# Graph network with seven edge passes on one core: wider index copies, the rescaling of running sums moved to ScalarE, and another order of convolution flips and row weighing

**Profiler page.** The page is one execution under the profiler, slowest core; times in us unless marked ns, Lnnn a source line. Parts: engine busy times, 40 slices in busy tenths (PEclk is TensorE's granted clock), DMA queues, the critical chain, the costliest instruction groups (busy, mean ns, idle before and its releaser), DMA issues. The chain is left out here.

```text
span 13873.3 us, 209115 instructions
## 1 busy us (share of the span) xinstructions
PE 8685.8 (63%) x52858; PEld 7028.6 (51%) x52859; DVE 10723.6 (77%) x16335; ACT 2809.5 (20%) x4518; POOL 6951.8 (50%) x7719
## 2 busy tenths in 40 slices
PE   4663577767778678773566636773666665666664
PEld 3552255553566446553555524552555554555554
DVE  7666479964899559985888867998677877677777
ACT  0110222223222232220444412221000000000000
POOL 3774057730777227760777706773344443344442
PEclk8555788878788788886888856665788888788887
DMA  4335754437444464451555612222233333333333
GB/s 179 113 112 131 266 165 105 104 53 295 112 105 104 113 260 106 105 93 28 141 147 145 141 23 51 54 54 23 86 96 92 93 95 69 95 93 93 95 93 65
DMA packets 720170, 1523.50 MB, mean 110 GB/s; under 512 B 364796, under 2 KB 416585, under 8 KB 680627
## 3 DMA queue, kind: packets, MB, share of 16 engines
q0 software_dynamic: 306624, 795.04, 24.1%
q1 hardware_dynamic: 413427, 727.07, 15.4%
HBM read 1050.48 MB, written 471.10 MB: 110 GB/s over the span
## 5 line engine op out<-in xcount | busy, mean ns | idle before, releaser
L967 POOL DMA_INDIRECT h<-table,edges_ring x3984 | 3785.5, 950 | 1291.0 <-issue 1161.1
L1146 PE MATMUL bank<-h,edges_onehot 128*128 128x260 f32 (+1 forms) x7968 | 2150.6, 431 | 717.6 <-DVE acc L1307 396.4
L1146 PEld LDWEIGHTS bank<-h,edges_onehot 128*128 128x128 f32 x7968 | 1693.8, 263 | 1130.2 <-DVE acc L1307 458.7
L1241 DVE TENSOR_TENSOR_SCAN bank<-edges_fresh,edges_top,bank 4x1024 f32<-4x1024 bf16 x660 | 1542.0, 2336 | 426.8 <-PE bank L1121 426.8
L967 POOL DMA_INDIRECT edges_rows<-table,edges_ring x1512 | 1492.3, 987 | 465.0 <-issue 415.7
L1121 PE MATMUL bank<-ident,edges_score 128*4 128x128 f32 x5280 | 1017.2, 358 | 953.1 <-DVE edges_score L1271 797.3
L1248 DVE TENSOR_TENSOR_SCAN edges_top<-edges_fresh,bank 4x1024 f32<-4x1024 bf16 x660 | 1497.0, 2268 | 0.2
L956 POOL COPY edges_ring<-src_idx 128x8 uint32 (+1 forms) x440 | 90.7, 207 | 2759.4 <-PE bank L1146 1356.4
L1121 PEld LDWEIGHTS bank<-ident,edges_score 128*4 128x4 f32 x5280 | 495.9, 104 | 1266.9 <-DVE edges_score L1271 841.9
L1307 DVE TENSOR_TENSOR acc<-acc,bank 128x260 f32 (+1 forms) x2640 | 919.8, 348 | 206.1 <-DVE acc L1297 59.8
L2010 POOL DMA_INDIRECT rec<-dst,slots x782 | 797.1, 1019 | 433.6 <-issue 433.2
(11 more groups left out here) (345 smaller groups left out, 16680.7 us busy)
## 6 DMA issues: line engine op xcount, KB each, us to landing
table<-x SPq DMA_DIRECT2D x154, 1040.0 KB, 7.9
edge_score<-edge_feat SPq DMA_DIRECT2D x220, 512.0 KB, 3.7
table<-h SPq DMA_DIRECT2D x77, 1040.0 KB, 7.9
table<-source_typed_rows SPq DMA_DIRECT2D x63, 1040.0 KB, 8.1
h<-table,edges_ring POOLq DMA_INDIRECT x3984
edge_feat<-edge_score SPq DMA_DIRECT2D x110, 512.0 KB, 3.0
dst_row<-dst_rows SPq DMA_DIRECT2D x71, 704.0 KB, 4.2
buf<-rec SPq DMA_DIRECT2D x44, 840.0 KB, 5.2
```

What stands on the lines that cost most here:

```text
L967: pool.indirect_dma_start(out=rows[s % R][:, j, :], out_offset=None, in_=table, in_offset=bass.IndirectOffsetOnAxis(ap=ring[:, s * ST + j: ...
L1146: ins = pe.matmul(sum_b[k % 3], onehot[s][:, j, :], rows[s][:, j, A0:W], start=j == k * GT, stop=j == (k + 1) * GT - 1)
L1241: v.tensor_tensor_scan(score_b[0:HEADS, :], fresh[s][:, 0:SLOTS_SB], score_b[0:HEADS, :], top[1 - s][:, SLOTS_SB - 1:SLOTS_SB], ALU.add, A ...
```

**Timings so far.**

| | before |
|---|---|
| median of 3 runs | 13878.64 us (13873.74 to 13880.02) |
| time of the profiled execution | 13875.03 us |
| its span in the profile | 13873.3 us |
| TensorE matmuls busy | 8685.8 us, 63% |
| TensorE weight loads busy | 7028.6 us, 51% |
| VectorE busy | 10723.6 us, 77% |
| ScalarE busy | 2809.5 us, 20% |
| GpSimd busy | 6951.8 us, 50% |
| mean granted TensorE clock | 0.778 of full speed |

**Computes.**

```python
# layers 0, 1, 2 of the first network ("plain" passes), and the third network ("scored")
e = leaky_relu(el[src] + er[dst], 0.2)          # 4 heads; scored: plus a term from edge features
m = segment_max(e, dst)
ex = exp(e - m[dst])
denom = segment_sum(ex, dst)
h_gat = segment_sum((ex / denom[dst])[:, :, None] * z[src], dst)
h_rel = segment_sum(ht[src, etype], dst)        # plain passes only

# the two convolutions of the fourth network ("convolution" passes)
k_j, v_j = k[src] + e, v[src] + e               # e = (edge_attr @ We), 4 heads of 32
alpha = einsum('ehc,ehc->eh', q[dst], k_j) / sqrt(32)
expa = exp(alpha - segment_max(alpha, dst)[dst])
out = segment_sum(expa / (segment_sum(expa, dst)[dst] + 1e-16) * v_j, dst)
```

**Patch.** Indices are copied into the ring for eight superblocks at once instead of one, the ring holds sixteen superblocks instead of eight, and the rolled loop of the gathers runs over sixteen superblocks instead of eight. The copy is now waited for where it is issued. The factor of the rescaling and the rescaling itself move from VectorE (two instructions at the start of the sums) to ScalarE (one for the factor, four for the heads, behind the weights of the same superblock). VectorE reads two of its four bin numbers ahead of the first sum and two behind the second scan. In the convolution passes TensorE flips the one-hot matrices ahead of the sums of the first three groups, reads the bin numbers behind those sums, and spreads the first half ahead of the fourth group's sum; VectorE weighs the rows behind the scores, makes the next one-hot matrices behind the first half of the convolution, and reads the places for them from SBUF instead of PSUM. In the plain and scored passes TensorE's and VectorE's orders stay but for the rescaling and the bin numbers.

```diff
--- before.py
+++ after.py
@@ -950,32 +950,33 @@
 
 def gather_rows(pool, g, table, index, ring, rows, ring_kept, sums_made, gathered):
 
-    R, TURN = len(rows), 2 * RING
-
-    def fetch(u, s):
-        pool.tensor_copy(ring[:, s * ST:(s + 1) * ST], index[:, tiles_of(u)]).then_inc(ring_kept, 1)
-
-    def one(q, s, more=True):
+    R, TURN, HALF = len(rows), 4 * RING, 2 * RING
+
+    def fetch(q, half):
+        turn, wide = q * 2 + half, HALF * ST
+        if isinstance(turn, int):
+            wide = min(wide, NTILES - turn * wide)
+        pool.tensor_copy(ring[:, half * HALF * ST:half * HALF * ST + wide],
+                         index[:, bass.ds(turn * (HALF * ST), wide)]).then_inc(ring_kept, 1)
+        pool.wait_ge(ring_kept, turn + 1)
+
+    def one(q, s):
         u = q * TURN + s
         hold(pool, sums_made, GPS * (u - R + 1))
-        park(pool)
-        if more:
-            fetch(u + 1, (s + 1) % TURN)
-        pool.wait_ge(ring_kept, u + 1)
+        if s % HALF == 0:
+            fetch(q, s // HALF)
         park(pool)
         for j in range(ST):
             pool.indirect_dma_start(out=rows[s % R][:, j, :], out_offset=None, in_=table,
                                     in_offset=bass.IndirectOffsetOnAxis(ap=ring[:, s * ST + j:s * ST + j + 1], axis=0)
                                     ).then_inc(gathered[s % R], 16)
-    fetch(0, 0)
     for s in range(TURN):
         one(0, s)
     with pool.Fori(1, NSUPER // TURN) as q:
         for s in range(TURN):
             one(q, s)
-    left = NSUPER % TURN
-    for s in range(left):
-        one(NSUPER // TURN, s, more=s < left - 1)
+    for s in range(NSUPER % TURN):
+        one(NSUPER // TURN, s)
 
 
 def attention_edges(g, name, table, index, scored_edges=False, conv=None):
@@ -991,7 +992,7 @@
         spare = g.h[:, :, :].rearrange("p b c -> p (b c)")
         rows = [spare[:, s * ST * W:(s + 1) * ST * W].rearrange("p (t c) -> p t c", c=W) for s in range(RING - 1)]
         rows.append(p.buffer("rows3", (P, ST, W))[:, :, :])
-        ring = p.buffer("ring", (P, 2 * RING * ST), U32)
+        ring = p.buffer("ring", (P, 4 * RING * ST), U32)
         onehot = [p.buffer(f"onehot{s}", (P, ST, P)) for s in range(RING)]
 
         if conv is None:
@@ -1008,13 +1009,13 @@
         top = [p.buffer(f"top{s}", (HEADS, SLOTS_SB)) for s in range(2)]
         fall = p.buffer("fall", (HEADS, 1))
         rate = [p.buffer(f"rate{s}", (P, HEADS)) for s in range(2)]
-        factor = p.buffer("factor", (P, HEADS))
+        factor = [p.buffer(f"factor{s}", (P, HEADS)) for s in range(2)]
         gathered, seen = g.gathered, p.gathers_before()
         (ring_kept, onehot_made, onehot_flipped, flipped_kept, dst_spread, score_made, score_turned, rising_made, top_made,
-         fall_made, top_turned, arg_made, weight_made, weight_kept, rate_made, sums_scaled, rows_weighted, sums_made, sums_taken,
+         fall_made, top_turned, arg_made, weight_made, weight_kept, rate_made, factor_made, sums_scaled, rows_weighted, sums_made, sums_taken,
          chain, cleared) = (p.semaphore(n) for n in (
              "ring_kept", "onehot_made", "onehot_flipped", "flipped_kept", "dst_spread", "score_made", "score_turned",
-             "rising_made", "top_made", "fall_made", "top_turned", "arg_made", "weight_made", "weight_kept", "rate_made", "sums_scaled",
+             "rising_made", "top_made", "fall_made", "top_turned", "arg_made", "weight_made", "weight_kept", "rate_made", "factor_made", "sums_scaled",
              "rows_weighted", "sums_made", "sums_taken", "chain", "cleared"))
         fresh_in = [p.semaphore(f"fresh_in{s}") for s in range(2)]
         if conv is not None:
@@ -1149,19 +1150,21 @@
 
                 def step(n, m, o):
 
-                    bins = []
+                    if n and conv is not None:
+                        flip_onehot(n)
                     if o:
                         for k in range(GPS - 1):
                             sum_group(o, k)
+                    if n and conv is None:
+                        flip_onehot(n)
                     if n:
-                        flip_onehot(n)
-                        bins += [load_bin(pe, g, number(n), k) for k in range(GPS)]
+                        bins = load_bins(pe, g, number(n))
+                    if n and conv is not None:
+                        spread_half(n, 0, bins)
                     if o:
                         sum_group(o, 3)
                     if n and conv is None:
                         spread_dst(n, bins)
-                    if n and conv is not None:
-                        spread_half(n, 0, bins)
                     if m:
                         turn_top(m)
                     if n and conv is not None:
@@ -1172,6 +1175,16 @@
 
             @block.scalar
             def _(act):
+                def scale_sums(m, first_bin):
+                    u, s = number(m), m[1] % 2
+                    az = g.acc[:, bass.ds(first_bin, 1), D:D + ZW].rearrange("p b c -> p (b c)")
+                    act.wait_ge(factor_made, u + 1)
+                    hold(act, sums_taken, GPS * u)
+                    for head in range(HEADS):
+                        part = az[:, head * HZ:(head + 1) * HZ]
+                        ins = act.activation(part, part, ACT.Copy, scale=factor[s][:, head:head + 1])
+                    ins.then_inc(sums_scaled, 1)
+
                 def narrow_ahead(n):
                     act.wait_ge(onehot_made, number(n) + 1)
                     hold(act, onehot_flipped, number(n))
@@ -1192,14 +1205,18 @@
                     if m:
                         u, s = number(m), m[1]
                         act.wait_ge(top_turned, u + 1)
-                        hold(act, sums_scaled, u - 1)
                         act.activation(rate[s % 2][:, :], fall_b, ACT.Exp).then_inc(rate_made, 1)
+                        act.wait_ge(rate_made, u + 1)
+                        act.activation(factor[s % 2][:, :], rate[s % 2][:, :], ACT.Identity,
+                                       bias=g.cold[:, bass.ds(u, 1)], scale=g.hot[:, bass.ds(u, 1)]).then_inc(factor_made, 1)
                         act.wait_ge(arg_made, u + 1)
                         hold(act, rows_weighted, u)
                         act.activation(weight_b, arg[:, :, :].rearrange("p t h -> p (t h)"), ACT.Exp).then_inc(weight_made, 1)
                         act.activation(zrows(s)[:, :, :, DH], arg[:, :, :], ACT.Exp).then_inc(weight_kept, 1)
                     if n and conv is None:
                         narrow_ahead(after(n))
+                    if m:
+                        scale_sums(m, load_bin(act, g, number(m), 0))
                 if conv is None:
                     narrow_ahead((0, 0))
                 superblocks(act, step)
@@ -1212,12 +1229,12 @@
 
                 LA = 3 if scored_edges else 2
                 LB = 0
-                LC = 1
+                LC = 0
 
                 def onehot_ahead(n):
 
                     hold(v, sums_made, GPS * (number(n) - RING + 1))
-                    make_onehot(v, g, number(n), onehot[n[1]], onehot_made, place_b)
+                    make_onehot(v, g, number(n), onehot[n[1]], onehot_made, place_b if conv is None else None)
 
                 def convolve_half(n, half, c):
                     u, s = number(n), n[1]
@@ -1287,16 +1304,6 @@
                     v.tensor_tensor(zr, zr, weight_t.unsqueeze(3).to_broadcast([P, ST, HEADS, DH]), ALU.mult
                                     ).then_inc(rows_weighted, 1)
 
-                def scale_sums(o, c, bins):
-                    u, s = number(o), o[1] % 2
-                    az = g.acc[:, bass.ds(bins[0], 1), D:D + ZW].rearrange("p b (h z) -> p (b h) z", h=HEADS)
-                    v.wait_ge(rate_made, u + 1)
-                    c.link(v.scalar_tensor_tensor(factor[:, :], rate[s][:, :], g.hot[:, bass.ds(u, 1)],
-                                                  g.cold[:, bass.ds(u, 1)].to_broadcast([P, HEADS]), ALU.mult, ALU.add))
-                    hold(v, sums_taken, GPS * u)
-                    v.tensor_tensor(az, az, factor[:, :].unsqueeze(2).to_broadcast([P, HEADS, HZ]), ALU.mult
-                                    ).then_inc(sums_scaled, 1)
-
                 def add_sums(o, k, bins):
                     u = number(o)
                     v.wait_ge(sums_made, GPS * u + k + 1)
@@ -1319,12 +1326,12 @@
                     if m:
                         scan_up(m)
                     if o:
-                        bins = load_bins(v, g, number(o))
-                        scale_sums(o, c, bins)
+                        bins = [load_bin(v, g, number(o), k) for k in range(2)]
                         add_sums(o, 0, bins)
                     if m:
                         scan_down(m)
                     if o:
+                        bins += [load_bin(v, g, number(o), k) for k in range(2, GPS)]
                         add_sums(o, 1, bins)
                     if m:
```

(6 more changed lines are left out.)

**Outcome.** Run time went down by 3.4%.

| | before | changed |
|---|---|---|
| median | 13879.33 us (4 runs) | 13406.48 us (4 runs, 13401.81 to 13408.49) |
| ratio | | 0.9658, 95% interval 0.9644 to 0.9671 |
| span of the profiled execution | 13873.3 us | 13400.0 us |
| TensorE matmuls busy | 8685.8 us | 8527.8 us |
| VectorE busy | 10723.6 us | 10400.3 us |

A forecast was written before the change was run, and what follows sets the result against it. It took a VectorE-TensorE waiting cycle to bound the convolutions, and full VectorE and GpSimd the plain and scored passes. 13879 - 363 (convolutions) - 44 (plain and scored) = 13472, so about 13470 us, range 13290 to 13660.

The forecast's parts named there:

- VectorE sheds the waits for bin numbers and the rescaling, 1.45 us a superblock: Convolutions, behind the upward scan: 0.7 us of bin-number idle and 0.75 us of rescaling with its gaps leave VectorE.
- The weighing fills 1.2 us of idle ahead of the scan and gives 0.7 us back between the halves: Convolutions: 1.22 us of weighing goes into VectorE's 2.0 us idle for turned scores; about 0.7 us of new wait between halves.
- TensorE's new order counted as a cost of 0.3 us: Convolutions: TensorE reads bin numbers behind twelve matmuls, so its first half may come 0.3 us late.
- 1.65 us forecast: Convolutions: the saving expected to stay of 2.65 us a superblock, 363 us over 220 superblocks.
- The plain and scored passes, 44 us: Three plain passes and the scored one: GpSimd sheds index-copy and loop costs, 0.1 us on each of 440 superblocks.
- The gated pass stays as it is: Gated pass: no change in time expected.
- The rival, ScalarE delays the plain passes by 1.5 us: ScalarE's added activations delay weighing and first sums 1.5 us in 440 plain and scored superblocks; about 14180 us, slower 0.04.

**Why the prediction came out, and which of its steps missed.**

The forecast was 13470 us in a range of 13290 to 13660 us; 13406 us was measured. The direction and about the size were right. A superblock of the two convolution passes went from 17.07 to 15.02 and 15.14 us, 433 of the 473 us. Three names are needed for it: VectorE ends the scores of a superblock, later it takes the convolution of the next one in two halves, and for each half it needs 16 matmuls of TensorE. The main cause is a pair. VectorE's chain from the end of the scores to the first half became 1.5 us shorter, and TensorE's chain to the same point became short enough not to hold it, because the one-hot flips moved ahead of the sums. Neither works alone. VectorE's shorter chain with TensorE's old order and the weighing in its old place left the convolutions at 17.05 us a superblock (13837 us in all, beside 13874 us for the kernel before). TensorE's new order alone on the kernel before took 13917 us, 1.0028 times as long. Both together, with the weighing in its old place, gave 15.26 us a superblock and 13474 us in all (beside 13895 us).

**VectorE sheds the waits for bin numbers and the rescaling, 1.45 us a superblock: right, as long as TensorE keeps up.** From the end of the scores to the first half 8.88 us became 7.39. With only the rescaling put back on VectorE the kernel took 13709 us, 287 us of the gain gone: 0.58 us there, and 0.64 us more between the halves that no sum of instructions gives. The split bin reads were not put back by themselves; that their 0.7 us is gone is read from VectorE's waits.

**The weighing fills 1.2 us of idle ahead of the scan and gives 0.7 us back between the halves: right in kind, its net too large.** VectorE's wait for the turned scores fell from 2.0 to 0.6 us, its wait for the second half rose from 0.26 to 0.91. With the weighing put back alone the kernel lost 52 us, 0.24 us a superblock, where 0.5 had been expected. It is the smallest part of the three.

**TensorE's new order counted as a cost of 0.3 us: this step failed.** The prediction looked only at the bin reads, which now stand behind twelve matmuls. VectorE's mean wait for the first half is 0.01 us, so nothing of that cost reaches it. And the prediction missed that TensorE had a branch of its own. This is one superblock of the kernel before, from the end of the scores (L1271) to the first half (L1232):

```profile
10606.73 1.22 DVE L1271 TENSOR_REDUCE edges_score<-h 128x32 f32<-128x1024 f32 x1
10608.01 1.57 PE L1121 MATMUL bank<-ident,edges_score 128*4 128x128 f32 x8 [3.76 <-DVE edges_score L1271]
10609.37 2.69 PE L1146 MATMUL bank<-edges_rows,edges_onehot 128*128 128x132 f32 x12
...
10611.90 1.04 PE L1086 MATMUL bank<-ident,edges_onehot 128*128 128x128 f32 x8
10613.05 1.02 ACT L1190 ACTIVATE edge_score<-bank 128x1024 f32<-128x1024 f32 x1 [10.48 <-PE bank L1086]
...
10615.99 0.39 PE L1111 MATMUL bank<-edges_w_e,edge_score 128*128 128x128 f32 x2
...
10616.61 0.68 DVE L1232 TENSOR_TENSOR h<-h,bank 128x512 f32<-128x512 f32 x1
```

The scores are turned, three groups are summed, the matrices flipped, ScalarE copies them for 1.02 us, and only then come the half's 16 matmuls; they end at 10616.38, 0.2 us ahead of VectorE. So a shorter chain of VectorE alone could gain little there: with TensorE's old order and the weighing in its old place the 8.88 us became 8.43, and the gap between the halves grew by as much. Putting the flips back behind the sums cost 423 us, nearly the whole gain of the kernel: the first half came 8.56 us after the scores, and VectorE, which was ready, waited 1.5 us of them. TensorE's first half then waits for ScalarE's copy, as the waits of that kernel show (10020 to 11400 us, 81 superblocks; the two lines are the two buffers of the copy):

```profile
PE bank L1109 <- ACT edges_onehotT L1201: 31.9, 40, 1.0
PE bank L1109 <- ACT edge_score L1201: 22.5, 40, 0.8
```

In the new order the copy runs under the sums, no such wait is left, and the fourth sum comes after the half. The Trainium skill, "TensorE: Matmul & The Clock Gate", the table of specs at its head, gives TensorE's queue a depth of 64 entries. By that the sequencer can be at the bin reads before the matmuls ahead of them are done; the trace agrees in 44 of 66 superblocks, in which TensorE is not idle ahead of the first half. In the other 22 it is idle with no other engine behind it, 16.2 us in all, so 0.25 us a superblock. This is near the 0.3 us of the prediction, but TensorE's first half is ready some 0.1 us ahead of VectorE even so.

**Kept: 1.65 us forecast, 2.0 us measured,** 433 instead of 363 us. That the total came so near is in part luck. The prediction's own terms without the 0.3 us, and so without TensorE's new order, would have given 1.95 us a superblock; with that order undone and all else of the change in place the convolutions gained nothing (17.05 us). The change held the part that let the forecast gain through, and the prediction had it as a cost.

**The plain and scored passes, 44 us: the number right (47 us), its reason wrong.** The prediction gave it to the index copies and the loop. With the old gathers put back the plain period stayed at 10.29 us and the kernel at 13392 us; with the rescaling back on VectorE it went to 10.41 us. So VectorE had set 10.4 us, and shedding the rescaling let the pass down to GpSimd's pace of gathers, 10.1 us a superblock with either kind of copy. (The mean of 10.28 us is longer because in the changed kernel the last six superblocks of each of these passes take 12 to 14 us; why stays open.) VectorE now waits for gathered rows there, as a wait list of the changed kernel shows (2100 to 2600 us):

```profile
DVE edges_spread L1293 <- DMA h<-table,edges_ring: 14.6, 20, 1.8
DVE edges_arg L1279 <- ACT edges_rate L1208: 13.7, 30, 0.9
```

**The gated pass stays as it is: not shown to have missed.** It uses the same gathers, and took 1407.1 instead of 1397.1 us. But where TensorE's flips alone were moved on the kernel before, with nothing changed in this pass, it took 1407.4 us, so 10 us are within what it varies by.

**The rival, ScalarE delays the plain passes by 1.5 us: did not come.** The second line above is what is left of it, 0.3 us a superblock, in a pass that GpSimd's gathers pace.

What stays open: why the low clock falls so often on TensorE's second half in some orders. It is in the traces (2.1 to 3.1 us of mean length for the same 16 matmuls), and its size fits the 0.64 us of the rescaling and the 0.46 us by which the gap between the halves grew, and ate the rest of VectorE's gain, under the old TensorE order, but no run changed the clock by itself. Of the 2.0 us a superblock that the flips' place is worth, 1.2 us lie ahead of the first half (8.56 against 7.39 us), and the waits for ScalarE's copy show them to be order. The other 0.9 us lie between the halves (3.24 against 2.34 us), where TensorE's 16 matmuls took 3.05 instead of 2.16 us; they are most likely the clock. The weighing behind the scores alone, on the kernel before, has no measured time.

**What to carry to other kernels.**

Where two engines' chains leave one event and meet again at another, write down both lengths before pricing a cut in one: here VectorE's 8.9 us and TensorE's 8.6 us ran side by side, so of a cut of 1.5 us in the first alone 0.45 us showed where they meet (8.88 to 8.43 us), and nothing in the end, as the next gap grew by 0.46 us; with TensorE's chain cut as well the superblock became 1.8 us shorter or more. A move that looks like a mere reordering can be the one that lets the other cut through. An instruction moved into another engine's wait pays only as far as the place that it left was not covering a second wait.

**What the runs showed of the hardware.**

The granted clock of TensorE fell and rose within a superblock, and the 16 matmuls of a second half took about 2.0 us at 1.00 and up to 3.7 us near the 1.2 GHz level (3.6 us at 0.54). VectorE waits for this block. The mean clock of the pass hides it: it is 0.88 in the kernel before, with 20 of 81 such blocks over 2.6 us, and 0.88 in the changed kernel with the weighing put back, with 3 of 90. In the kernel before and in the one with VectorE's shorter chain alone the slow blocks came in a repeating pattern, about one of four and two of three.

In the convolutions of the changed kernel some gathers took up to 1.8 us instead of 0.95 (min/median/max of one in ns):

```profile
L970 POOL DMA_INDIRECT h<-table,edges_ring x556: 940/946/1799, 9999.2 to 11381.3; - x186
```

In the kernel before the longest in the same stretch was 0.97 us. All 85 gathers of this stretch that took more than 1.0 us (1.56 us on average) run beside VectorE's one-hot instruction, which now has both operands in SBUF; with the index copies of before put back there are 85 too, up to 1.58 us, and with one operand in PSUM there is none. One of them:

```profile
10605.65 1.22 DVE L946 TENSOR_TENSOR edges_onehot<-place,places 128x1024 f32<-128x1024 f32 x1
...
10605.88 1.80 POOL L970 DMA_INDIRECT edges_rows<-table,edges_ring  x1 [0.30 <-issue]
```

The Trainium skill, "SBUF — State Buffer", section "SBUF: two separate sides", says that a VectorE instruction with two SBUF inputs and a GpSimd instruction that reads SBUF contend. The trace agrees: the gather beside it is 0.6 us longer on average and 0.85 us at most, and VectorE's instruction is not (1.22 us). GpSimd has idle time in the convolutions, so it cost nothing here.

ScalarE needs four activations of 0.31 us each, 0.96 us in all, for the rescaling that VectorE did in one instruction of 0.30 us. It is the better place only because ScalarE has room (27% busy in the changed kernel).
